# Output stage: the norm of y moved from VectorE to ScalarE, with a tile's steps placed over one tile more

## The diff under test

VectorE no longer writes `yn = (y - mean) * r`. It makes a small `shift = -mean * r` (128x4 elements) instead, and ScalarE writes `yn = r * y + shift` with four activations of 128x256. The program orders change too: ScalarE does the affine step of tile t-2 first, then the silu of t, then the norm of t-1; TensorE does the projection of t-2 ahead of the turn of t-1.

```diff
--- before.py
+++ after.py
@@ -1563,6 +1563,7 @@
     y, yn = sb("y", [P, J, Q, 2 * P]), sb("yn", [P, J, Q, 2 * P])
     moments, mv = sb("moments", [P, J, Q, 6]), sb("mv", [P, J, Q, 2])
     var, r, power = sb("var", [P, J, Q]), sb("r", [P, J, Q]), sb("power", [P, Q])
+    shift = sb("shift", [P, J, Q])
     xn, sz = sb("xn", [P, J, T]), sb("sz", [P, J, HALVES, T])
     v, vs = sb("v", [P, J, HALVES, T]), sb("vs", [P, J, HALVES, T])
     res = sb("res", [P, J, Q, C])
@@ -1572,8 +1573,8 @@
     ya_loaded, yb_loaded, x1_loaded = ([sem(f"{s}{j}") for j in range(J)]
                                        for s in ("ya_loaded", "yb_loaded", "x1_loaded"))
     stored = [es.kept_semaphore(f"ou_stored{j}") for j in range(J)]
-    y_made, measured, averaged, var_made, r_made, yn_made = map(
-        sem, ("y_made", "measured", "averaged", "var_made", "r_made", "yn_made"))
+    y_made, measured, averaged, var_made, r_made, shift_made, yn_made = map(
+        sem, ("y_made", "measured", "averaged", "var_made", "r_made", "shift_made", "yn_made"))
     y_turned, v_made, xn_made, z_made, sz_made, vs_made, out_made, res_made = map(
         sem, ("y_turned", "v_made", "xn_made", "z_made", "sz_made", "vs_made", "out_made", "res_made"))
     block = es.enter_context(nc.Block())
@@ -1651,13 +1652,11 @@
             wait(dve, r_made, t.upto(1, 1 - J))
             nc.vector.tensor_scalar(var[:, t.j, :], mv[:, t.j, :, 1], LN_EPS, None, ALU.add).then_inc(var_made, 1)
 
-        def normalize(t):
+        def make_shift(t):
             wait(dve, r_made, t.upto(1, 1))
-            wait(dve, y_turned, t.upto(1, 1 - J))
-            for q in range(Q):
-                ins = nc.vector.tensor_scalar(yn[:, t.j, q, :], y[:, t.j, q, :], mv[:, t.j, q, 0:1], r[:, t.j, q:q + 1],
-                                              ALU.subtract, ALU.mult)
-            ins.then_inc(yn_made, 1)
+            wait(dve, yn_made, t.upto(1, 1 - J))
+            nc.vector.scalar_tensor_tensor(out=shift[:, t.j, :], in0=mv[:, t.j, :, 0], scalar=-1.0, in1=r[:, t.j, :],
+                                           op0=ALU.mult, op1=ALU.mult).then_inc(shift_made, 1)
 
         def gate(t):
             wait(dve, v_made, t.upto(1, 1))
@@ -1673,10 +1672,10 @@
                 gate(back(t, 2))
             average(t)
             if back(t, 1):
-                normalize(back(t, 1))
+                make_shift(back(t, 1))
 
         for_tiles(dve, tiles, J, body, alone=2)
-        normalize(Tile(tiles // J - 1, J - 1, J))
+        make_shift(Tile(tiles // J - 1, J - 1, J))
         for j in (J - 2, J - 1):
             gate(Tile(tiles // J - 1, j, J))
 
@@ -1715,15 +1714,15 @@
 
         def body(t):
             take_z(t)
+            if back(t, 2):
+                take_out(back(t, 2))
             if back(t, 1):
                 turn_y(back(t, 1))
-            if back(t, 2):
-                take_out(back(t, 2))
 
         for_tiles(pe, tiles, J, body, alone=2)
+        take_out(Tile(tiles // J - 1, J - 2, J))
         turn_y(Tile(tiles // J - 1, J - 1, J))
-        for j in (J - 2, J - 1):
-            take_out(Tile(tiles // J - 1, j, J))
+        take_out(Tile(tiles // J - 1, J - 1, J))
 
     @block.scalar
     def _(act):
@@ -1734,6 +1733,14 @@
             wait(act, z_made, t.upto(1, 1))
             wait(act, vs_made, t.upto(1, 1 - J))
             nc.scalar.activation(sz[:, t.j, :, :], z_ps[:, :, :], ACT.Silu).then_inc(sz_made, 1)
+
+        def normalize(t):
+            wait(act, shift_made, t.upto(1, 1))
+            wait(act, y_turned, t.upto(1, 1 - J))
+            for q in range(Q):
+                ins = nc.scalar.activation(yn[:, t.j, q, :], y[:, t.j, q, :], ACT.Identity, scale=r[:, t.j, q:q + 1],
+                                           bias=shift[:, t.j, q:q + 1])
+            ins.then_inc(yn_made, 1)
 
         def affine(t):
             wait(act, y_turned, t.upto(1, 1))
@@ -1754,20 +1761,26 @@
                .then_inc(stored[t.j], 16)
 
         def body(t):
+            if back(t, 2):
+                affine(back(t, 2))
             silu(t)
+            if back(t, 1):
+                normalize(back(t, 1))
             if back(t, 3):
                 store(back(t, 3))
-            if back(t, 1):
-                affine(back(t, 1))
             if back(t, 2):
                 copy_out(back(t, 2))
 
         for_tiles(act, tiles, J, body, alone=2)
-        affine(Tile(tiles // J - 1, J - 1, J))
-        store(Tile(tiles // J - 1, J - 3, J))
-        for j in (J - 2, J - 1):
-            copy_out(Tile(tiles // J - 1, j, J))
-            store(Tile(tiles // J - 1, j, J))
+        last = Tile(tiles // J - 1, J - 1, J)
+        affine(last.moved(-1))
+        normalize(last)
+        store(last.moved(-2))
+        for t in (last.moved(-1), last):
+            if t is last:
+                affine(t)
+            copy_out(t)
+            store(t)
         for j in range(J):
             act.wait_ge(stored[j], tiles // J * 16)
```

## The program it belongs to

```python
y = y.transpose(0, 2, 1).reshape(Bb, Hh, Ww, -1)
mu = jnp.mean(y, axis=-1, keepdims=True)
var = jnp.mean(jnp.square(y - mu), axis=-1, keepdims=True)
y = (y - mu) * jax.lax.rsqrt(var + LN_EPS) * ln_w + ln_b
y = y * jax.nn.silu(z)
return y @ W_out.T
...
x = x + _L1_conv_ref(_gn(x), ...)      # z is half of _gn(x) @ W_in.T
```

## Baseline

| | before |
|---|---|
| median of the runs | 28736.1 us |
| the profiled execution's own time | 28718.56 us |
| its span | 28715.8 us |
| output phase, first to last instruction | about 27710 to 28716 us |
| 28200 to 28600 us: busy PE, DVE, ACT, POOL of 400 us | 297.8, 333.2, 156.1, 187.6 us |
| the same stretch: granted TensorE clock, DMA share | 0.88, 0.67 |
| idle of PE ahead of the turn of y, 27750 to 28650 us | 237.8 us, ended by DVE (norm of y) |

### Its profile

One profiled execution on the slowest core, in us unless ns is written; L12 is line 12 of the kernel. 1 busy time (PEld: TensorE's weight loads), 2 busy tenths in 40 slices (PEclk: granted clock), 3 DMA queues, 4 the chain that ended last, 5 costly groups with the idle time before them and its releaser, 6 DMA issues. The chain is left out here.

```text
span 28715.8 us, 561453 instructions
## 1 busy us (share of the span) xinstructions
PE 24266.6 (85%) x162116; PEld 18790.8 (65%) x162116; DVE 26960.2 (94%) x27371; ACT 25337.8 (88%) x50927; POOL 22334.4 (78%) x10462
## 2 busy tenths in 40 slices
PE   7999778888888888888888888888888888888877
PEld 4666337777777777777777666666666666666665
DVE  6999779999999999999999999999999999999988
ACT  6777449999999999999999999999999999999963
POOL 2111009999999999999999988989889999999974
PEclk8999989999999999999999999999999999999998
DMA  4111333333333333333333333333333333333346
GB/s 162 40 38 38 117 132 116 117 116 117 116 117 116 117 117 116 116 115 117 117 117 117 125 125 124 128 125 127 126 126 128 125 127 126 127 127 125 127 155 197
DMA packets 1634542, 3419.42 MB, mean 119 GB/s; under 512 B 262496, under 2 KB 854880, under 8 KB 1625576
## 3 DMA queue, kind: packets, MB, share of 16 engines
q1 hardware_dynamic: 1542632, 3210.00, 33.8%
q0 software_dynamic: 23552, 168.85, 1.4%
q10 hardware_dynamic: 67584, 33.56, 0.4%
HBM read 2890.26 MB, written 521.67 MB: 119 GB/s over the span
## 5 line engine op out<-in xcount | busy, mean ns | idle before, releaser
L1242 POOL TENSOR_TENSOR sc_hC<-sc_h,sc_Cb 128x1024 f32<-128x1024 f32 x8192 | 19201.1, 2374 | 2097.1 <-DVE sc_h L1392 2080.5
L1392 DVE TENSOR_TENSOR_SCAN sc_h<-sc_dA,sc_h,sc_b_ps 128x512 f32<-128x512 f32 x16256 | 19418.4, 1259 | 327.1 <-ACT sc_dA L1314 127.3
L1314 ACT ACTIVATE sc_dA<-sc_dt,sc_A 128x512 f32<-128x512 f32 x16384 | 10650.4, 712 | 0.0
L1325 ACT ACTIVATE sc_bT_s<-sc_duT,sc_BT 128x256 f32<-128x256 f32 x24576 | 10422.2, 498 | 139.5 <-PE sc_b_ps L1478 120.5
L1499 PE MATMUL sc_y_ps<-sc_ident,sc_hC 128*128 128x128 f32 x65536 | 9039.4, 285 | 192.4 <-DVE sc_yo L1403 102.2
L1478 PE MATMUL sc_b_ps<-sc_ident,sc_bT_s 128*128 128x128 f32 x49152 | 7221.8, 287 | 2262.0 <-DVE sc_h L1392 1371.1
L1478 PEld LDWEIGHTS sc_b_ps<-sc_ident,sc_bT_s 128*128 128x128 f32 x49152 | 5566.7, 145 | 4416.8 <-DVE sc_h L1392 2881.9
L1499 PEld LDWEIGHTS sc_y_ps<-sc_ident,sc_hC 128*128 128x128 f32 x65536 | 7965.5, 148 | 597.1 <-issue 473.2
L1490 PE MATMUL sc_f_ps<-sc_xd,sc_by_rows 16*128 16x512 f32 x3072 | 1768.7, 656 | 1068.7 <-DVE sc_dt L1362 1016.9
L1378 DVE TENSOR_TENSOR sc_b_ps<-sc_du,sc_f_ps 128x1024 f32<-128x1024 f32 x1536 | 1887.9, 1229 | 411.5 <-issue 225.5
L400 POOL TENSOR_TENSOR at_inverse_wide<-at_inverse,at_ones 128x128 f32<-128x128 f32 x512 | 205.5, 401 | 2075.9 <-DVE at_inverse L634 2075.9
(11 more groups left out here) (158 smaller groups left out, 21246.5 us busy)
## 6 DMA issues: line engine op xcount, KB each, us to landing
sc_Cb<-C_scratch SPq DMA_DIRECT2D x4096, 512.0 KB, 3.7
sc_u<-u_scratch SPq DMA_DIRECT2D x512, 512.0 KB, 4.9
y_scratch<-sc_yo SPq DMA_DIRECT2D x512, 512.0 KB, 3.3
sc_yp<-y_scratch SPq DMA_DIRECT2D x256, 512.0 KB, 4.0
u_scratch<-cv_us POOLq DMA_DIRECT2D x32, 2048.0 KB, 7.2
u_scratch<-cv_uc POOLq DMA_DIRECT2D x32, 2048.0 KB, 6.6
ou_ya<-y_scratch SPq DMA_DIRECT2D x128, 512.0 KB, 4.5
ou_yb<-y_scratch SPq DMA_DIRECT2D x128, 512.0 KB, 5.5
```

The costliest lines, as they stand in the source:

```text
L1242: nc.gpsimd.tensor_tensor(hC[:, n % NH, :, :], h[:, n, :, :], Cb[:, piece % NC, n % QS, :].unsqueeze(1).to_broadcast([P, 2, T]), ALU.mult)\
L1314: ins = nc.scalar.activation(dA[:, n % ND, half, :], dt[:, tile.j, half, :], ACT.Exp, scale=A[:, tile.k, half, n:n + 1])
L1325: ins = nc.scalar.activation(bT_s[:, (tile.j * PER_S + at) % 2, c, :], duT[:, tile.j, c, :], ACT.Copy, scale=BT[:, tile.j, c, n:n + 1])
L1392: nc.vector.tensor_tensor_scan(tile.along(h[:, n, half, :]), tile.along(dA[:, n % ND, half, :]), tile.along(b_ps[:, n % 2, half, :]), star ...
```

## On the chip

Run time stayed within half a per cent, down by 0.45%.

| | before | after |
|---|---|---|
| median of the runs | 28752.04 us | 28622.77 us |
| ratio of the times | 1 | 0.9955, 95% interval 0.9942 to 0.9968 |
| span of the profiled execution | 28715.8 us | 28598.0 us |
| mean time from gate to gate in the output phase | 7.73 us | 6.72 us |

The account below looks back on a forecast made before the run. VectorE, busy 83%, was taken to bound the output phase at 7.83 us a tile; afterwards loops bind at 7.2 to 7.3, so about 0.6 x 128 = 75 us less, a few given back: 28663 us, between 28560 and 28765.

Parts of the forecast that it names:

- the 2.1 us of norm taken from VectorE: Output phase: the norm of y costs VectorE 4 x 0.529 = 2.1 us a tile, which the change removes.
- VectorE's busy share of 83%: Output phase before the change, 7.83 us a tile: VectorE busy 83% was taken to bound the work.
- about 5.5 us of work a tile: Output phase: VectorE was forecast to fall to about 5.5 us a tile once the norm is removed.
- The loop through the norm: Output phase: gate, average, variance, shift, norm on ScalarE, turn, affine step; 6.9 us a tile if gate and variance run undisturbed.
- the stretched means: Gate 1.67 and variance 0.99 us, seen as stretched by the GpSimd add of 2.53; they make the loop 8.4 us.
- a mixture of 7.2 to 7.3: Output phase: the expected period in us a tile, a mixture of the forecast loop times.
- The other forecast loop: Output phase: affine step, gate, projection and next turn within one period; 6.6 us, about 7.0 with the slow clock share.
- The outcome that the forecast feared: Add falls on gate and variance in most tiles; 8.4 us binds, about 28800 us; slower by over 0.2% had chance 0.11.
- the 75 us forecast: Whole output phase: the expected gain, about 0.6 us a tile x 128 tiles.
- The norm on ScalarE: Output phase: at most 4 x 0.498 = 2.0 us a tile on ScalarE, busy 39%; 1.6 to 2.0 in the loop.
- the mean granted clock of 0.88: TensorE in the output phase: the slow share of its clock raises the projection and turn loop from 6.6 to about 7.0 us.
- Fill and drain: Output phase: filling and draining one more tile's stage gives back a few us of the gain.

## Afterwards

### Why the prediction came out right in its time, and wrong in its cause

The forecast was 28663 us, within 28560 to 28765, and faster; measured were 28622.77 us, 129 us less than before where 75 were forecast. The sign and the range held. The reasons held in part: the loop that limits the new kernel was forecast nearly right, but the gain was booked on the part of the change that alone loses time. That the sum still came out on the right side owes something to luck.

**The main cause.** In the kernel before, VectorE's gate, variance and norm were stretched by 1.79 us a tile on average (1.604 in the place of 1.225 us, 1.137 in the place of 0.170, 4 x 0.518 in the place of 4 x 0.408), because some of them met GpSimd's add of 2.35 us and stood still until it was over. With that add cut to 128x32 elements (the rest of y a constant) the old kernel's time from gate to gate fell from 7.73 to 6.14 us, and its time from 28738.7 to 28531.68 us. The change takes this held time down to 0.04 us a tile. Most of that is the work of the order, which brings it to 0.45 us: with the new orders alone and the norm left on VectorE the kernel took 28629.45 us (ratio 0.9960, interval 0.9946 to 0.9974), not to be told from the 0.9955 (0.9942 to 0.9968) of the whole change. The swap of turn and projection on TensorE alone gave 0.9965. With the add cut, the new orders won nothing over the old ones (6.26 us from gate to gate against 6.14).

**The hold itself.** The gate that began 0.41 us after an add took 3.03 us, and ended one undisturbed gate after the add. The Trainium skill, "SBUF — State Buffer", section "Who interferes with whom", states that a VectorE instruction in a two-port mode, or one with two SBUF inputs against a GpSimd instruction that reads SBUF, contends with GpSimd for a shared pair of ports, and that the one that issues second fully blocks until the first is done. The trace agrees, with those 3.03 us of a gate that has two SBUF inputs. The section also states that an instruction with at most one SBUF input, outside those modes, does not contend. The measuring of y has one SBUF input, and it stayed at a mean of 0.409 to 0.413 us in every kernel, with the add and without; the trace does not show an instruction's mode.

**The step that failed: what the parts of the change are worth.** The prediction booked the 2.1 us of norm taken from VectorE as the gain, and the new order only as the source of a loop that eats most of it. It is the other way round. With the norm moved and the old orders kept, the kernel took 28965.23 us, 227 us more than before, 9.49 us a tile: the norm then stands behind the silu, the silu behind z, z behind the projection, and the projection behind the turn that needs the norm of the tile before. With the orders alone the whole gain was there. VectorE's busy share of 83% was read as work, when about 1.8 us of each 7.7 were waiting inside instructions. The forecast that VectorE would still have about 5.5 us of work a tile does not follow from the rows either: 83% of 7.83 us less 2.1 us is 4.4 us. In the kernel after it was busy for 3.66 us a tile (325.69 us over 89 tiles).

**The loop through the norm: right in its steps.** Gate, average, variance, shift, norm, turn and affine step were forecast as one closed loop, 6.9 us undisturbed and 8.4 us with the stretched means, and a mixture of 7.2 to 7.3 was chosen. The timeline after shows this loop step by step in 6.71 us, and cutting the add from the kernel after changes nothing (6.72 to 6.68). The forecast's own terms, with 0.3 us for the handovers from engine to engine, add up to 6.4 to 6.75 us and not to 6.9, and the stretched means add 1.26 us to that and not 1.5. The other forecast loop, gate, projection, turn and affine step, was put at 6.6 us, and at 7.0 with a slower clock; in the kernel after, its projection was done 0.24 us before the turn began. What failed is the mixture: the means of the kernel before were carried over to a kernel in which VectorE sits idle for some 3 us ahead of each gate, which is room for the add. The outcome that the forecast feared, the add on gate and variance in most tiles, came in 18 and 2 of the 128. In these kernels the hold belongs to where two instructions fall in time, and does not move with the instruction. The period was put about 0.5 us too high (7.2 to 7.3 for 6.72). The period before was put 0.1 us too high as well, 7.83 from one stretch for 7.73 over the phase. What is left, 0.43 us x 128 = 55 us, is the difference between the 75 us forecast and the 129 measured.

**The norm on ScalarE: sized a little too low.** It was given 1.6 to 2.0 us, the upper end as four times the 0.498 us of another activation of 128x256. It takes 2.08 us from the first start to the last end, at 0.587 to 0.590 us for one (the four overlap a little). The activation that the price was borrowed from reads its scale from an operand and has no bias; this one reads both. "ScalarE: Activation LUTs" in the Trainium skill, section "What ACT_TABLE_LOAD costs", gives 186 ns and 0.833 ns a column with fixed scale and bias, and about 93 ns more for each that is read from a [128,1] operand; an estimate from this page of the Trainium skill for 256 columns and two operands is 585 ns, and the trace agrees with 587. The cost of this is seen when the add is cut: 6.68 us a tile with the norm on ScalarE against 6.26 with it on VectorE and the same orders. In the real kernel the moved norm repays these 0.4 us by freeing the gate from the add (held time 0.45 to 0.04), so that its net worth is 0.08 us a tile, 10 us in all, less than the runs can tell from zero.

**The clock.** The prediction kept the mean granted clock of 0.88 and added 0.4 us for it to the loop of gate, projection, turn and affine step. The steady stretch after shows 1.00. In the kernel before TensorE idled up to 4.4 us at a time for the norm, and parts of its projections ran at the lower of its two levels, 1.2 GHz; after, its longest waits are about 2.4 us. The clock followed the other changes here: with the add cut from the kernel before, and no change to TensorE's own work, it rose to 0.98. What the higher clock gave back was not tried by itself.

**Fill and drain** were put at a few us, and the trace agrees. From the first add to the first gate it is 16.1 us after and 13.8 before, from the last gate to the end 9.1 and 9.0: 2.4 us more in all.

**What stays open.** That the new order keeps the add off the variance and the norm is shown by the traces; why it does was not tried by itself. Measured from the start of the gate before it, the add began at 0.0 to 8.6 us in the kernel before, in 86 of 124 cases within the first 3 us, which is where gate, average, variance and norm run, and in 35 after more than 7 us, close to the next gate. With TensorE's order alone changed it began at 2.9 to 6.1 us, and in the kernel after at 3.1 to 5.6 us, when these steps are over or nearly so. GpSimd's waits for the load of y in 27800 to 28400 us, before, with TensorE's order alone, and after (us in total, times, longest us):

```profile
POOL ou_y L1620 <- DMA ou_yb<-y_scratch: 196.0, 58, 5.2
```
```profile
POOL ou_y L1620 <- DMA ou_yb<-y_scratch: 81.5, 52, 3.0
```
```profile
POOL ou_y L1621 <- DMA ou_yb<-y_scratch: 64.2, 64, 2.4
```

So in most tiles of all three the add begins when its load has landed, but the wait for it falls from 3.4 us to 1.6 and 1.0. In the program a load of y is issued behind a load of x1 that waits for an earlier projection, and the swap moves the projection ahead of the turn. That this ties the loads, and with them the add, to the gate is the likely reason. A run that only shifts the loads would tell.

### What to carry to other kernels

Before booking an engine's busy time as work, compare the mean of each of its instructions with its median or minimum: here a short instruction with a mean of 1 us and a median of 0.17 was waiting inside itself, and it pays to look in the timeline for what runs beside it on GpSimd. Here held time was cured by placing the two engines' work at different times in the period: one swap in a program order did it, while moving the work to another engine alone made a longer loop. When a change has two parts, price each alone: here one part by itself costs 227 us and the other brings the whole gain.

### What the runs showed of the hardware

A VectorE `tensor_scalar` of only 128x4 elements took up to 2.348 us, 14 times its 0.170 us, when it met GpSimd's add, while `bn_stats` on 128x256 elements never left 0.400 to 0.426 us in any of these kernels, though with the new orders and the norm on VectorE about half of them (260 of 512) overlap an add. The hold goes the other way too: the add's median is 2.35 us, but its mean before was 2.53 and its longest 3.43 us. The kernel before shows both directions in one place:

```profile
27753.44 1.23 DVE L1666 TENSOR_TENSOR ou_vs<-ou_v,ou_sz 128x1024 f32<-128x1024 f32 x1 [0.95 <-DVE ou_moments L1643]
27753.76 3.11 POOL L1620 TENSOR_TENSOR ou_y<-ou_ya,ou_yb 128x1024 f32<-128x1024 f32 x1 [3.00 <-issue]
...
27754.99 1.91 DVE L1652 TENSOR_SCALAR ou_var<-ou_mv 128x4 f32<-128x4 f32 x1
```

The add began inside a gate, which kept its 1.23 us, and ended 2.20 us after the gate did, close to its undisturbed 2.35. The variance step that began during this add ended with it, at 27756.90 against 27756.87.
